# New item orders for blocks 1 to 7 of a one-core attention and feed-forward kernel

### Which function is being tuned?

```python
def _forward(x, qkv_w, qkv_norm_w, proj_w, proj_norm_w, norm_w, s):
    h = _rmsnorm(x, qkv_norm_w, eps)
    qkv = h @ _weight_quant(qkv_w).T          # weights become -1, 0, 1 times a scale
    ...
    def step(S, qkv_c):                       # chunks of 128 rows, 16 heads of 32
        scores = jnp.einsum('bhtd,bhsd,hts->bhts', qi, ki, mask)
        intra = jnp.einsum('bhts,bhsd->bhtd', scores, vi)
        cross = jnp.einsum('bhtd,ht,bhde->bhte', qi, lam_t, S)
        o = scale * (intra + cross)
        kv = jnp.einsum('bhtd,ht,bhte->bhde', ki, lam_rev, vi)
        return (lam_T * S + kv, o)
    ...
    out = _rmsnorm(_rmsnorm(out, norm_w, 1e-06), proj_norm_w, eps) @ _weight_quant(proj_w).T
...
xn = _layernorm(x)
x = x + _forward(xn, ...) + down(silu(gate(xn)) * up(xn))    # hidden size 2048
```

### What was edited?

Only the lists of SECOND_ORDER and STEADY_ORDER change, on all five engines. Each holds the same items as before; no instruction, tile or wait is added, removed or altered, apart from which item a shared bank is taken over from. Block 0 keeps its order. The SP lists, VectorE's ends and the matmul lists are shown; where only an end of a list is shown, the rest is reordered too.

```diff
 SECOND_ORDER = {
     "PE": [
-        ('K', 0), ('V', 0), ('Q', 0), ('G', 0), ('U', 0), ('SC', 0, 0), ('V', 1), ('O', 0, 0), ('OX', 0, 0), ('SC', 0, 1),
-        ('Q', 1), ('K', 1), ('G', 1), ('O', 0, 1), ('KV', 0), ('U', 1), ('G', 2), ('OX', 0, 1), ('SC', 1, 0), ('U', 2),
-        ('KV', 1), ('O', 1, 0), ('SC', 1, 1), ('K', 2), ('Q', 2), ('G', 3), ('OX', 1, 0), ('O', 1, 1), ('OX', 1, 1),
-        ('SC', 2, 0), ('U', 3), ('KV', 2), ('O', 2, 0), ('SC', 2, 1), ('Q', 3), ('K', 3), ('G', 4), ('U', 4), ('OX', 2, 0),
-        ('O', 2, 1), ('SC', 3, 0), ('OX', 2, 1), ('D', 0, 0), ('O', 3, 0), ('SC', 3, 1), ('KV', 3), ('K', 4), ('G', 5),
-        ('OX', 3, 0), ('O', 3, 1), ('Q', 4), ('OX', 3, 1), ('U', 5), ('G', 6), ('V', 2), ('SC', 4, 0), ('U', 6), ('G', 7),
-        ('U', 7), ('V', 3), ('O', 4, 0), ('SC', 4, 1), ('Q', 5), ('K', 5), ('KV', 4), ('OX', 4, 0), ('D', 0, 1), ('G', 8),
-        ('O', 4, 1), ('SC', 5, 0), ('OX', 4, 1), ('D', 0, 2), ('U', 8), ('O', 5, 0), ('SC', 5, 1), ('K', 6), ('KV', 5),
-        ('Q', 6), ('G', 9), ('U', 9), ('OX', 5, 0), ('D', 0, 3), ('D', 1, 0), ('O', 5, 1), ('SC', 6, 0), ('OX', 5, 1),
-        ('KV', 6), ('G', 10), ('U', 10), ('G', 11), ('O', 6, 0), ('U', 11), ('SC', 6, 1), ('Q', 7), ('K', 7), ('D', 1, 1),
-        ('D', 1, 2), ('D', 1, 3), ('G', 12), ('U', 12), ('OX', 6, 0), ('O', 6, 1), ('OX', 6, 1), ('SC', 7, 0), ('G', 13),
-        ('U', 13), ('KV', 7), ('O', 7, 0), ('SC', 7, 1), ('PJ', 0), ('OX', 7, 0), ('PJ', 1), ('G', 14), ('O', 7, 1),
-        ('U', 14), ('OX', 7, 1), ('G', 15), ('U', 15), ('D', 2, 0), ('D', 2, 1), ('D', 2, 2), ('D', 2, 3), ('D', 3, 0),
-        ('D', 3, 1), ('D', 3, 2), ('D', 3, 3), ('PJ', 2), ('PJ', 3),
+        ('K', 0), ('Q', 0), ('G', 0), ('V', 0), ('U', 0), ('SC', 0, 0), ('V', 1), ('G', 1), ('O', 0, 0), ('SC', 0, 1),
+        ('Q', 1), ('K', 1), ('KV', 0), ('U', 1), ('G', 2), ('OX', 0, 0), ('O', 0, 1), ('OX', 0, 1), ('SC', 1, 0), ('U', 2),
+        ('KV', 1), ('O', 1, 0), ('SC', 1, 1), ('K', 2), ('Q', 2), ('G', 3), ('U', 3), ('G', 4), ('OX', 1, 0), ('O', 1, 1),
+        ('SC', 2, 0), ('OX', 1, 1), ('KV', 2), ('U', 4), ('O', 2, 0), ('SC', 2, 1), ('K', 3), ('Q', 3), ('D', 0, 0),
+        ('OX', 2, 0), ('O', 2, 1), ('G', 5), ('OX', 2, 1), ('SC', 3, 0), ('U', 5), ('KV', 3), ('O', 3, 0), ('SC', 3, 1),
+        ('K', 4), ('G', 6), ('OX', 3, 0), ('O', 3, 1), ('Q', 4), ('OX', 3, 1), ('V', 2), ('U', 6), ('V', 3), ('SC', 4, 0),
+        ('G', 7), ('U', 7), ('O', 4, 0), ('SC', 4, 1), ('Q', 5), ('KV', 4), ('K', 5), ('D', 0, 1), ('OX', 4, 0), ('D', 0, 2),
+        ('O', 4, 1), ('D', 0, 3), ('SC', 5, 0), ('OX', 4, 1), ('G', 8), ('U', 8), ('KV', 5), ('O', 5, 0), ('SC', 5, 1),
+        ('K', 6), ('OX', 5, 0), ('G', 9), ('Q', 6), ('U', 9), ('G', 10), ('D', 1, 0), ('O', 5, 1), ('OX', 5, 1),
+        ('SC', 6, 0), ('U', 10), ('G', 11), ('O', 6, 0), ('SC', 6, 1), ('Q', 7), ('K', 7), ('KV', 6), ('U', 11),
+        ('OX', 6, 0), ('G', 12), ('D', 1, 1), ('D', 1, 2), ('O', 6, 1), ('OX', 6, 1), ('U', 12), ('SC', 7, 0), ('PJ', 0),
+        ('D', 1, 3), ('O', 7, 0), ('OX', 7, 0), ('SC', 7, 1), ('G', 13), ('KV', 7), ('U', 13), ('D', 2, 0), ('G', 14),
+        ('O', 7, 1), ('OX', 7, 1), ('PJ', 1), ('U', 14), ('D', 2, 1), ('G', 15), ('U', 15), ('D', 2, 2), ('D', 2, 3),
...
     "DVE": [
...
-        ('D', 2, 1), ('NR', 1), ('BC', 13), ('NZ', 1), ('UL', 15), ('ZT', 2), ('D', 2, 2), ('ZT', 3), ('D', 2, 3),
-        ('D', 3, 0), ('D', 3, 1), ('BC', 14), ('BC', 15), ('D', 3, 2), ('D', 3, 3), ('PJ', 2), ('PJ', 3), ('ST', 1),
-        ('XN', 1), ('XC', 1), ('TH', 2), ('TH', 3),
...
+        ('D', 2, 1), ('TH', 1), ('NZ', 1), ('UL', 15), ('BC', 13), ('D', 2, 2), ('ZT', 2), ('ZT', 3), ('D', 2, 3),
+        ('D', 3, 0), ('D', 3, 1), ('ST', 1), ('D', 3, 2), ('D', 3, 3), ('BC', 14), ('PJ', 2), ('BC', 15), ('XN', 1),
+        ('PJ', 3), ('XC', 1), ('TH', 2), ('TH', 3),
...
     "SP": [
...
-        ('K', 7), ('Q', 7), ('BL', 10), ('BX', 8), ('KT', 7), ('BL', 11), ('BX', 9), ('TH', 0), ('BL', 12), ('BX', 10),
-        ('LW', 17), ('BL', 13), ('BX', 11), ('TH', 1), ('BL', 14), ('BX', 12), ('BL', 15), ('BX', 13), ('ZT', 2), ('YS', 0),
-        ('ZT', 3), ('BX', 14), ('BX', 15), ('YS', 1), ('YS', 2), ('YS', 3), ('MC', 0), ('LW', 18), ('TH', 2), ('LW', 19),
...
+        ('BX', 4), ('ZT', 1), ('BL', 7), ('KT', 6), ('BX', 5), ('BL', 8), ('BX', 6), ('Q', 7), ('BL', 9), ('K', 7),
+        ('KT', 7), ('BX', 7), ('BL', 10), ('BX', 8), ('BL', 11), ('BX', 9), ('BL', 12), ('TH', 0), ('BX', 10), ('BL', 13),
+        ('BX', 11), ('BL', 14), ('BX', 12), ('TH', 1), ('BL', 15), ('ZT', 2), ('ZT', 3), ('BX', 13), ('YS', 0), ('YS', 1),
+        ('LW', 16), ('BX', 14), ('BX', 15), ('LW', 17), ('MC', 0), ('YS', 2), ('LW', 18), ('YS', 3), ('TH', 2), ('LW', 19),
...
 STEADY_ORDER = {
     "PE": [
-        ('K', 0), ('V', 0), ('V', 1), ('Q', 0), ('TA', 0), ('TA', 1), ('TB', 0), ('TC', 0), ('TB', 1), ('TC', 1), ('TD', 0),
-        ('SC', 0, 0), ('TD', 1), ('TA', 2), ('TA', 3), ('O', 0, 0), ('SC', 0, 1), ('TB', 2), ('KV', 0), ('TC', 2),
-        ('OX', 0, 0), ('Q', 1), ('K', 1), ('TD', 2), ('TB', 3), ('O', 0, 1), ('TC', 3), ('TA', 4), ('OX', 0, 1),
-        ('SC', 1, 0), ('TB', 4), ('TC', 4), ('KV', 1), ('TD', 3), ('O', 1, 0), ('SC', 1, 1), ('K', 2), ('Q', 2), ('TA', 5),
-        ('TD', 4), ('TB', 5), ('OX', 1, 0), ('TA', 6), ('O', 1, 1), ('TC', 5), ('SC', 2, 0), ('TB', 6), ('TC', 6),
-        ('D', 0, 0), ('OX', 1, 1), ('KV', 2), ('TD', 5), ('TD', 6), ('O', 2, 0), ('SC', 2, 1), ('Q', 3), ('K', 3), ('TA', 7),
-        ('TA', 8), ('D', 0, 1), ('OX', 2, 0), ('O', 2, 1), ('SC', 3, 0), ('TB', 7), ('OX', 2, 1), ('TB', 8), ('KV', 3),
-        ('TC', 7), ('O', 3, 0), ('SC', 3, 1), ('K', 4), ('Q', 4), ('TD', 7), ('TC', 8), ('D', 0, 2), ('OX', 3, 0),
-        ('O', 3, 1), ('D', 0, 3), ('TD', 8), ('V', 2), ('SC', 4, 0), ('V', 3), ('OX', 3, 1), ('TA', 9), ('TA', 10),
-        ('O', 4, 0), ('SC', 4, 1), ('Q', 5), ('TB', 9), ('KV', 4), ('K', 5), ('TB', 10), ('TC', 9), ('D', 1, 0),
-        ('OX', 4, 0), ('O', 4, 1), ('SC', 5, 0), ('TC', 10), ('TD', 9), ('D', 1, 1), ('OX', 4, 1), ('D', 1, 2), ('TD', 10),
-        ('O', 5, 0), ('SC', 5, 1), ('Q', 6), ('TA', 11), ('KV', 5), ('TA', 12), ('K', 6), ('TB', 11), ('TC', 11),
-        ('OX', 5, 0), ('O', 5, 1), ('TB', 12), ('TC', 12), ('SC', 6, 0), ('PJ', 0), ('OX', 5, 1), ('D', 1, 3), ('TD', 11),
-        ('TD', 12), ('KV', 6), ('O', 6, 0), ('SC', 6, 1), ('K', 7), ('TA', 13), ('TA', 14), ('TB', 13), ('Q', 7), ('PJ', 1),
-        ('OX', 6, 0), ('TC', 13), ('TB', 14), ('O', 6, 1), ('TD', 13), ('OX', 6, 1), ('SC', 7, 0), ('D', 2, 0), ('TA', 15),
-        ('O', 7, 0), ('SC', 7, 1), ('KV', 7), ('TC', 14), ('TB', 15), ('TC', 15), ('TD', 14), ('OX', 7, 0), ('O', 7, 1),
-        ('OX', 7, 1), ('TD', 15), ('D', 2, 1), ('D', 2, 2), ('D', 2, 3), ('D', 3, 0), ('D', 3, 1), ('D', 3, 2), ('D', 3, 3),
-        ('PJ', 2), ('PJ', 3),
+        ('K', 0), ('V', 0), ('Q', 0), ('TA', 0), ('TA', 1), ('TB', 0), ('TC', 0), ('TB', 1), ('TC', 1), ('TD', 0),
+        ('SC', 0, 0), ('V', 1), ('TD', 1), ('TA', 2), ('TA', 3), ('O', 0, 0), ('KV', 0), ('SC', 0, 1), ('Q', 1), ('K', 1),
+        ('TB', 2), ('TC', 2), ('TB', 3), ('TD', 2), ('TC', 3), ('OX', 0, 0), ('O', 0, 1), ('SC', 1, 0), ('TA', 4),
+        ('OX', 0, 1), ('TD', 3), ('TB', 4), ('TC', 4), ('TA', 5), ('O', 1, 0), ('SC', 1, 1), ('KV', 1), ('K', 2), ('TD', 4),
+        ('Q', 2), ('TB', 5), ('TA', 6), ('D', 0, 0), ('OX', 1, 0), ('O', 1, 1), ('SC', 2, 0), ('TC', 5), ('OX', 1, 1),
+        ('TB', 6), ('TC', 6), ('KV', 2), ('TD', 5), ('O', 2, 0), ('SC', 2, 1), ('K', 3), ('Q', 3), ('TA', 7), ('TD', 6),
+        ('D', 0, 1), ('OX', 2, 0), ('O', 2, 1), ('TA', 8), ('OX', 2, 1), ('SC', 3, 0), ('TB', 7), ('TB', 8), ('O', 3, 0),
+        ('KV', 3), ('SC', 3, 1), ('Q', 4), ('K', 4), ('TC', 7), ('TC', 8), ('D', 0, 2), ('OX', 3, 0), ('TD', 7), ('D', 0, 3),
+        ('TD', 8), ('O', 3, 1), ('V', 2), ('SC', 4, 0), ('TA', 9), ('OX', 3, 1), ('V', 3), ('TA', 10), ('TB', 9), ('KV', 4),
+        ('O', 4, 0), ('SC', 4, 1), ('K', 5), ('TB', 10), ('Q', 5), ('TC', 9), ('D', 1, 0), ('OX', 4, 0), ('TC', 10),
+        ('TD', 9), ('O', 4, 1), ('D', 1, 1), ('OX', 4, 1), ('SC', 5, 0), ('D', 1, 2), ('TD', 10), ('TA', 11), ('KV', 5),
+        ('O', 5, 0), ('SC', 5, 1), ('TA', 12), ('Q', 6), ('K', 6), ('TB', 11), ('TB', 12), ('TC', 11), ('PJ', 0),
+        ('OX', 5, 0), ('O', 5, 1), ('SC', 6, 0), ('TC', 12), ('D', 1, 3), ('OX', 5, 1), ('KV', 6), ('TD', 11), ('TD', 12),
+        ('O', 6, 0), ('SC', 6, 1), ('K', 7), ('TA', 13), ('Q', 7), ('TA', 14), ('TB', 13), ('OX', 6, 0), ('O', 6, 1),
+        ('PJ', 1), ('OX', 6, 1), ('TC', 13), ('SC', 7, 0), ('TB', 14), ('TD', 13), ('D', 2, 0), ('TA', 15), ('O', 7, 0),
+        ('SC', 7, 1), ('TC', 14), ('TB', 15), ('KV', 7), ('TC', 15), ('OX', 7, 0), ('O', 7, 1), ('TD', 14), ('OX', 7, 1),
+        ('D', 2, 1), ('TD', 15), ('D', 2, 2), ('D', 2, 3), ('D', 3, 0), ('D', 3, 1), ('D', 3, 2), ('D', 3, 3), ('PJ', 2),
+        ('PJ', 3),
...
     "DVE": [
...
```

(21 more changed lines are left out.)

6 lines of the change are left out of this document (3 added, 3 removed), and 124 rows, old and new, of tables (SECOND_ORDER, STEADY_ORDER).

### Where does the old version spend its time?

The page is one execution under the profiler, slowest core; times in us unless marked ns, Lnnn a source line. Parts: engine busy times, 40 slices in busy tenths (PEclk is TensorE's granted clock), DMA queues, the critical chain, the costliest instruction groups (busy, mean ns, idle before and its releaser), DMA issues.

```text
span 1386.0 us, 26734 instructions
## 1 busy us (share of the span) xinstructions
PE 1301.0 (94%) x10060; PEld 887.2 (64%) x10060; DVE 1073.3 (77%) x2118; ACT 649.3 (47%) x1275; POOL 299.3 (22%) x296
## 2 busy tenths in 40 slices
PE   5899998999969999999999999999999999999999
PEld 2455555544448776677758777487775877678675
DVE  6988985899857689577886779676895768867666
ACT  7955533566524444344534444353443444434342
POOL 5600000255511133111231112211222112311111
PEclk9999999999989999999999999999999999999999
DMA  8242243468795456644576554664476445655441
GB/s 316 77 138 63 85 102 96 133 213 235 231 230 192 117 158 177 167 149 137 151 177 198 159 144 144 172 201 127 126 205 165 148 126 169 163 154 179 105 123 47
DMA packets 242558, 214.89 MB, mean 155 GB/s; under 512 B 147456, under 2 KB 212992, under 8 KB 240768
## 3 DMA queue, kind: packets, MB, share of 16 engines
q1 hardware_dynamic: 242144, 213.18, 54.1%
q10 hardware_dynamic: 288, 0.01, 0.0%
HBM read 130.82 MB, written 23.07 MB: 111 GB/s over the span
## 4 chain that ended last, share of the span: by engine, by line
PE 66%; DVE 13%; DMA 6%; SPq 4%; issue 4%; POOL 4%; ACT 3%; DVEq 0%; ACTq 0%; POOLq 0%
PE bank L680 35%; PE bank L812 27%; SPq L1227 3%; PE bank L722 2%; DMA k_stack<-k_parts 2%; DVE arena L1102 1%; DMA wide<-up_t 1%; DVE wide L1661 1%; DVE stage L988 1%; PE bank L749 1%; DMA q_stack<-q_parts 1%; DVE xt L988 1%; SPq L1229 1%; DVE arena L989 1%; POOL wide L1207 1%
## 5 line engine op out<-in xcount | busy, mean ns | idle before, releaser
L812 PE MATMUL bank<-wide 128*128 128x256 f16 x4032 | 474.7, 273 | 3.6 <-DVE wide L1167 3.6
L812 PEld LDWEIGHTS bank<-wide 128*128 128x128 f16 x4032 | 389.1, 98 | 54.2 <-DVE wide L1167 4.9
L680 PE MATMUL bank<-wd_hi,arena 128*128 128x512 f16 x1024 | 318.2, 380 | 2.5 <-DVE arena L988 2.5
L1197 POOL TENSOR_TENSOR wide<-wide 128x512 f32<-128x512 f32 x96 | 128.8, 1341 | 643.2 <-ACT wide L959 643.2
L680 PE MATMUL bank<-wd_lo,arena 128*128 128x512 f16 x512 | 194.6, 380 | 0.0
L680 PE MATMUL bank<-xt,wide 128*128 128x512 f16 x768 | 174.9, 381 | 6.9 <-ACT sg L965 2.5
L680 PEld LDWEIGHTS bank<-wd_hi,arena 128*128 128x128 f16 x1024 | 100.4, 98 | 117.1 <-issue 4.3
L1102 DVE SCALAR_TENSOR_TENSOR arena<-bank,small,arena 128x512 f32<-128x512 f32 x160 | 119.5, 747 | 54.9 <-PE bank L680 46.6
L680 PEld LDWEIGHTS bank<-xt,wide 128*128 128x128 f16 x768 | 73.9, 99 | 93.0 <-issue 5.8
L680 PE MATMUL bank<-ht,wq 128*128 128x256 f16 x1024 | 128.2, 274 | 0.8 <-issue 0.8
L1030 DVE TENSOR_TENSOR sm<-bank,mask 128x512 f32<-128x512 f32 x128 | 87.8, 686 | 47.3 <-PE bank L722 46.9
(11 more groups left out here) (215 smaller groups left out, 1829.4 us busy)
## 6 DMA issues: line engine op xcount, KB each, us to landing
wide<-made SPq DMA_DIRECT2D x96, 896.0 KB, 5.7
made<-wide SPq DMA_DIRECT2D x16, 896.0 KB, 5.3
k_stack<-k_parts SPq DMA_DIRECT2D x192, 64.0 KB, 2.6
q_stack<-q_parts SPq DMA_DIRECT2D x192, 64.0 KB, 2.2
arena<-x SPq DMA_DIRECT2D x8, 1024.0 KB, 5.9
out<-arena SPq DMA_DIRECT2D x32, 256.0 KB, 2.4
xin<-x SPq DMA_DIRECT2D x30, 256.0 KB, 5.1
stage<-up_t SPq DMA_DIRECT2D x4, 1024.0 KB, 5.3
```

The lines of the kernel that those rows point to most:

```text
L680: last = e.matmul(dst, a, b, start=start and n == 0, stop=stop and n == len(lhs) - 1)
L812: last = e.matmul(dst, tile_weights(h, n // 2, w, k), tile_x(n % 2, b, k), start=start and (k, n) == (0, 0), stop=(k, n) == (1, 2), skip_g ...
L1197: e.tensor_tensor(up[h % 2], up[h % 2], gt[h % 3], ALU.mult).then_inc(po["GT"].sem, 1)
```

### How fast was the old version?

| | us |
|---|---|
| median of 3 runs | 1384.76 (1383.27 to 1387.58) |
| the profiled execution | 1387.77 |
| its span, first to last instruction | 1386.0 |
| busy: PE, DVE, ACT, POOL | 1301.0 (94%), 1073.3 (77%), 649.3 (47%), 299.3 (22%) |
| PE weight loads | 887.2 (64%) |
| mean busy share of the DMA engines, rate | 54.1%, 155 GB/s |

### What was predicted before the run?

The matmul engine was taken as the bound, busy 157.0 of 164.0 us in block 3. Terms -22 - 2.5 + 1.8 + 1.5 + 5 + 2 - 8 = -22.2 us took 1387.8 to 1365.6, as a median 1362.6 us; range 1346 to 1382.

### Did it help?

The edit saved 1.3% of the run time.

The changed kernel takes 1364.94 us (median, 1364.27 to 1366.31), beside 1384.01 us for the kernel before on the same chip (1378.5 to 1387.58): ratio 0.9867, 95% interval 0.9833 to 0.9901, so faster by 1.3%, clear of noise. Predicted were 1362.6 us, in a range of 1346 to 1382. The profiled execution took 1366.31 us with a span of 1364.6; before, the span was 1386.0, so the traces differ by 21.4 us.

The account below looks back on a forecast made before the run.

Parts of the forecast that it names:

- part 6: Passage from block 1 to 2: copies for SC(0,0) about 0.8 us later, V1 (1.7) still to do: +2 us.
- part 4: End of a block: D(3,2) ahead of XC1 lets PJ2 start at once, but the wait moves before PJ3: +1.5 us.
- Part 1: Stack copies before SC in blocks 2 to 7: more matmul work covers them, leaving 4 of 26.1 us: -22 us.
- s=0 8.5 and 8.5: Matmul work covering the copies before SC(0,0), blocks 2 to 7: 8.5 us both before and after the change.
- rival B: New SP order puts weight loads ahead of copies at s=1, 3, 5; 22 us of waits, about 1384 us; chance 0.11.
- Part 2: TD(1) after SC(0,0): V1 moved there gives 1.7 us of cover for TC1 on VectorE: -2.5 us.
- Part 3: KV(0) comes 16.6 us of work after K0 (18.7 before), waiting for a transpose behind loads of x: +1.8 us.
- part 5: Other turns of blocks 2 to 7: shorter distances leave 0.3 to 1 us to spare, not sure to hold: +5 us.
- The step on the clock: Half-speed clock after the end-of-block wait: nothing counted, since that wait stays.
- Rival C: VectorE hands over late at six places of a block: 36 us in six blocks, 1394 us; chance 0.07.
- Part 7: Block 1: waits before SC(2,0), for sg and before D(3,0) mostly go, 10 off and 2 new: -8 us.
- Rival D: Half the gain: reserves below the spread of landings, half of parts 1 and 7 stays: -7, 1377 us; chance 0.20.

Follow-up runs that it names:

- SP before: The changed kernel with the whole SP list of blocks 2 to 7 taken from the kernel before, all else as changed: 1385.2 us, ratio 1.001.
- V1 back: The changed kernel with V1 put back ahead of Q0 on TensorE, ScalarE and VectorE in blocks 2 to 7: 1363.3 us, ratio 0.982.
- LW19 early: The changed kernel with weight load LW19 moved from last to right behind LW18 in the SP order of blocks 2 to 7: 1354.6 us, ratio 0.976.
- block 1 alone: The kernel before with only the new orders of block 1, blocks 2 to 7 keeping their old orders: 1379.2 us, ratio 0.998.
- tail and hold: The changed kernel, blocks 2 to 7: TD15 ahead of D(2,1); on VectorE O(7,1) ahead of TC15, UL14, UL15, NR1, XN1 moved: 1370.7 us, ratio 0.988.
- tail back: The changed kernel with TD15 ahead of D(2,1), UL15 and NR1 ahead of D(2,2), XN1 ahead of D(3,0) in blocks 2 to 7: 1363.1 us, ratio 0.983.

### Why was the prediction right, and where it was not?

**The bound and the sum.** That copies set the waits before SC was right, and so was the total. But four terms were off: at s = 0 and in part 6 it cost 9.3 and 5.4 us more than forecast, in part 4 it brought 4.0 in waits and 5.0 in clock more, and the small terms brought 5.0. That these 14.7 and 14.0 us cancelled is luck.

**Part 1.** For s = 1 to 7 the size held: of 24.0 us, 1.5 is left, 1.0 of it at s = 5. The reasons held in part. SP before, with the old queue list, has no wait at s = 1, 2, 6 and 7, so there the matmul order made the reserve, also at s = 2, where I had credited the queue; at s = 3, 4 and 5 it took both. The failed step is the line "s=0 8.5 and 8.5", from which I took nothing to come. Equal work says nothing when the queue ahead of the copies has changed. I had compared SP's lists step by step within a block and not across its end: LW19 went from ahead of XT0 to the last place, which is directly in front of the next block's first copies. This is **rival B's mechanism at a place that it did not name**. At the places it named, s = 1 and 3 wait 0.4 us in all and s = 5 waits 1.0. The rival got 0.11; with its right place it was worth 9.3 us, and the forecast survived since the whole rival was priced at 22.

**Part 2.** Right: of 2.9 us before TD(1), 0.2 are left. **Part 3.** Nothing came of the 1.8; V1 back has the wait at 2.9 us over five blocks and LW19 early at 0.3, both within the bounds of the prediction.

**Part 4.** "The wait is not gone, it stands before PJ3" was right: 1.98 us in five blocks, after 2.48 before PJ2. I had +0.3 a block; the wait itself is 0.5 us shorter. But 0.9 us of waiting now stands ahead of it, before D(3,0) and D(3,1), and is booked under part 5. From OX(7,1) to the next block's K0, at full speed, it is 25.4 us now and was 25.1 (blocks 3 and 6): +0.3 to +0.4, as forecast. PJ2's 1.7 us run inside the wait, and the chain (NR1, ST1, XN1, XC1) ends 2.1 us later after OX(7,1), where I had 1.9. The reasons I gave for its lateness are shown for about half of the wait (1.98 to 0.94 us with the turns put back); that GpSimd holding O(7,1) and UL14, which no step of mine had, is the other cause is not shown, since no run removed both without a new wait. The step on the clock failed: with the wait behind PJ2 instead of ahead of it, the profile grants full speed after it in the three blocks where it had been half. The four us after it in block 5, where the earlier trace rows has 0.57:

```profile
880.30:884.30 4.00, 4.00 (x23) 2.03 (x24) 3.37 (x6) 0.44 (x2) 0.00 (x0) 1.00 1.15 237
```

That is 5.0 us which I counted at nothing because "that wait stays". Part of it is luck: block 1 alone, with the old wait, lost the clock in one block and not in three.

**Part 5.** 2.6 us for 5, and from other places. New are 0.62 before D(3,0) in six blocks (UL15, late behind TD15), 0.27 before D(3,1) in five and 1.2 in all before TD14. Gone are 2.1 before TD13 and, in block 7, 1.7 of half-speed clock behind a wait of 2.15 us before SC(4,0); the rest is small. Of the six places I listed only OX(7,1) costs anything, 0.3 us in all. **Rival C**, with 36 us, did not happen.

**Part 6.** The step "the copies for SC(0,0) come about 0.8 us later, and V1 (1.7) is still to do" was mis-sized in both. Counted from D(3,3) the last copy is issued 4.0 us later: MC0 0.9, YS2 and YS3 behind it about 1, and TH2 and TH3, whose issues took 2.51 and 3.68 us instead of 1.24 and 2.70, for the rest. And V1 costs 3.4 us and not 1.7, as it runs where the profile grants half speed:

```profile
410.80:415.00 4.20, 4.20 (x14) 1.90 (x15) 1.71 (x3) 0.79 (x2) 0.00 (x0) 0.50 1.13 371
```

0.50 is the 1.2 GHz level, after a stretch in which the matmul engine was busy for 10 of 14 us, its last 4.4 idle before SC(0,0). The gap was indeed not shorter than 12 us.

**Part 7.** Right in size and mostly in place: the 3.0 us at the block's start stayed and the sg waits went; new are 2.5 us before O(7,0) and 1.7 before O(6,0). What the prediction missed is that these 8 us were partly lent: the arithmetic that builds the last weights ended only 1.2 us earlier (BC15 at 381.5 instead of 382.7) while D(3,3) came 8 us earlier, and SC(0,0) of block 2 came 4.0 us earlier. Block 1 alone, expected at -3, brought 4.2 by the medians on its chip and 11.2 by the spans, too uncertain to test this.

**Rival D** (half of it, through reserves below the spread of landings) did not happen: the reserves of s = 1 to 7 held, and in block 1 what was forecast came.

### What carries over to other kernels?

When lists are reordered, follow each queue across the end of the loop body: the last large load of one turn stands in front of the first small copy of the next, and here that one place cost 10 us, beside the 20 that the whole change brought. Saved matmul time before a fixed chain on another engine is lent, not given: look for what else must end before the next stage. A wait that moves can also move the clock: tail and hold lost 5.1 us to half speed behind a 2.16 us wait at a new place. And a late chain can have several causes in series; an experiment that removes one and shows nothing has not cleared it.

### What did the runs show of the hardware?

**A small copy behind a large load.** The six 64 KB copies issued 0.5 to 3.7 us behind LW19, an 896 KB load, in block 5 were 3.8 to 7.0 us in flight; with LW19 early, where a 256 KB store goes just ahead of them and the last such load 21 us ahead, 2.1 to 2.8.

**VectorE is held by GpSimd.** An instruction with two inputs in SBUF that starts early in GpSimd's multiplication (line 1198, 1.27 us) takes 1.52 us where it takes 0.43, and 1.64 where it takes 0.74 (lines 1066 and 990, both in every block). Where only 0.6 us of GpSimd's is left, line 1066 takes 0.87, and in the kernel before, where 0.13 to 0.21 us was left, the instruction that is now line 990 took its usual 0.75. The Trainium skill, "SBUF — State Buffer", section "SBUF: two separate sides", says that these two share a port pair under an exclusive lock; the trace agrees. In blocks 2 to 7 of the changed kernel KV0, KV3, O(3,1), O(7,1), UL2 and UL14 meet it, about 29 us of VectorE's time, nearly all off the path.

**The clock after one and the same wait.** In the tail and hold run TD15 waits 2.16 us in every block. D(2,1) behind it ran at half speed in blocks 2, 5 and 6 and at full speed in the others. Blocks 4 and 5:

```profile
860.20:862.80 2.60, 2.60 (x15) 1.48 (x16) 1.70 (x4) 2.10 (x6) 0.94 (x2) 1.00 0.23 47
1023.70:1026.30 2.60, 2.60 (x7) 0.91 (x6) 0.89 (x3) 1.59 (x4) 1.56 (x1) 0.50 0.97 182
```

Waits at other places differ more than their lengths do. Behind 2.48 us ahead of PJ2, half speed followed in 4 of 10 block ends (the kernel before, block 1 alone). Behind 1.98 us between PJ2 and PJ3 it followed in none of 40 (the changed kernel and seven runs with the same block end). Why isn't shown.

**Spread.** The kernel before ranged from 1376.1 to 1395.8 us in 20 executions and SP before from 1379.8 to 1388.6 in 10, against 1364.3 to 1366.3 for the changed kernel and 1354.2 to 1355.5 with LW19 early, 4 each. That copies without a reserve make a kernel vary is not shown: tail back and tail and hold have the reserves and range over 7.4 and 7.6 us in 4 executions each.
